# Reordering ScalarE and VectorE in the attention steps, and a gated-product stage with fixed GpSimd turns

**Profile.** One profiled execution on the slowest core, in us unless ns is written; L12 is line 12 of the kernel. 1 busy time (PEld: TensorE's weight loads), 2 busy tenths in 40 slices (PEclk: granted clock), 3 DMA queues, 4 the chain that ended last, 5 costly groups with the idle time before them and its releaser, 6 DMA issues. The chain is left out here.

```text
span 1869.5 us, 26539 instructions
## 1 busy us (share of the span) xinstructions
PE 1504.1 (80%) x7884; PEld 892.7 (48%) x7914; DVE 1394.3 (75%) x2267; ACT 1040.9 (56%) x1877; POOL 532.3 (28%) x344
## 2 busy tenths in 40 slices
PE   0267887877877757999999999967777774799998
PEld 0245555655555433444444444423333331688887
DVE  7658878888788745777777777749999998345444
ACT  1368888888888742222222222258889896333332
POOL 4157676676676520000000000023333332000000
PEclk9888988888988878999999999979999997899999
DMA  3012222223222112333333333238888887788887
GB/s 116 10 40 92 88 89 101 80 92 103 80 92 91 68 79 109 134 136 136 135 135 136 135 136 135 112 128 297 299 297 298 294 299 254 269 312 310 318 320 255
DMA packets 107215, 308.90 MB, mean 165 GB/s; under 512 B 18847, under 2 KB 36774, under 8 KB 107046
## 3 DMA queue, kind: packets, MB, share of 16 engines
q1 hardware_dynamic: 84134, 274.85, 41.1%
q0 software_dynamic: 6144, 16.79, 3.2%
q10 hardware_dynamic: 16896, 16.78, 2.6%
HBM read 156.48 MB, written 151.88 MB: 165 GB/s over the span
## 5 line engine op out<-in xcount | busy, mean ns | idle before, releaser
L840 ACT ACTIVATE gu_up<-gu_ps 128x1024 f32<-128x1024 f32 x96 | 98.3, 1024 | 370.9 <-PE gu_ps L774 370.9
L772 PE MATMUL gu_ps<-xhi,ffn 128*128 (+1 forms) x768 | 291.8, 380 | 15.1 <-DVE xlo L880 15.1
L773 PE MATMUL gu_ps<-xlo,ffn 128*128 (+1 forms) x768 | 291.6, 380 | 0.0
L774 PE MATMUL gu_ps<-xhi,ffn 128*128 (+1 forms) x768 | 291.6, 380 | 0.0
L1242 PE MATMUL dn_ps<-ffn,dn_hi 128*128 128x256 f16 x768 | 210.7, 274 | 40.8 <-DVE dn_lo L1257 40.3
L772 PE MATMUL hd_ps<-xhi,ffn 128*128 (+1 forms) x384 | 148.9, 388 | 85.0 <-ACT hd_gate L1096 71.4
L1243 PE MATMUL dn_ps<-ffn,dn_hi 128*128 128x256 f16 x768 | 210.4, 274 | 0.0
L1244 PE MATMUL dn_ps<-ffn,dn_lo 128*128 128x256 f16 x768 | 210.4, 274 | 0.0
L1219 ACT ACTIVATE dn_int<-dn_prod,factor 128x3072 int16<-128x3072 f32 x32 | 91.3, 2855 | 185.8 <-DMA dn_prod<-prod_scratch 82.5
L1118 POOL TENSOR_SCALAR hd_sigq<-hd_sig 128x1024 uint16<-128x1024 f32 x96 | 113.8, 1186 | 239.1 <-ACT hd_sig L1104 164.2
L599 PE MATMUL ps_v<-x1t,wv 128*128 128x512 f32 x256 | 156.8, 767 | 21.8 <-ACT x1t L508 21.7
(11 more groups left out here) (168 smaller groups left out, 3340.0 us busy)
## 6 DMA issues: line engine op xcount, KB each, us to landing
up_scratch<-gu_up SPq DMA_DIRECT2D x96, 512.0 KB, 2.6
hd_up<-up_scratch SPq DMA_DIRECT2D x96, 512.0 KB, 5.0
prod_scratch<-hd_prod SPq DMA_DIRECT2D x96, 512.0 KB, 3.6
dn_prod<-prod_scratch SPq DMA_DIRECT2D x32, 1536.0 KB, 8.6
h_scratch<-h SPq DMA_DIRECT2D x32, 512.0 KB, 2.6
x2t_scratch<-x2t SPq DMA_DIRECT2D x32, 512.0 KB, 2.7
gu_xin<-x2t_scratch SPq DMA_DIRECT2D x32, 512.0 KB, 4.0
dn_res<-h_scratch SPq DMA_DIRECT2D x32, 512.0 KB, 4.3
```

Source lines behind the costliest of these rows:

```text
L772: pe.matmul(ps[:, i * CH:(i + 1) * CH], wa, hi, start=(h == 0), stop=False)
L773: pe.matmul(ps[:, i * CH:(i + 1) * CH], wa, lo, start=False, stop=False)
L774: mm = pe.matmul(ps[:, i * CH:(i + 1) * CH], wb, hi, start=False, stop=(h == KH - 1))
```

**Timings so far.**

| | before |
|---|---|
| median of 3 runs | 1875.2 us |
| the profiled execution, its own time | 1871.33 us |
| its span in the profile | 1869.5 us |
| mean granted PE clock | 0.931 |
| busy, of the whole span | PE 1504.1, DVE 1394.3, ACT 1040.9, POOL 532.3 us |
| first and last store of h1 (one per chunk) | 150.0 and 690.7 us |
| from 1300 to 1540 us: busy of 240 | DVE 240.00, ACT 216.13, PE 187.97, POOL 79.33 us |

**Computes.**

```python
h = tok(x, expr)                        # gene + expression + position embedding, LayerNorm, gamma, beta   -> h0
x1 = layernorm(h)                       # (h - mean) / sqrt(var + eps), over 256 features
v = x1 @ Wv.T                           # complex rotation, then a running sum over 1024 positions
m = cumsum(v * exp(1j t f))
h = h + real(m * exp(-1j t f)) @ Wo.T   #                                                                   -> h1
x2 = act_qdq(layernorm(h))              # 16-bit quantisation by the largest value of the whole tensor
up, gate = act_qdq(x2 @ Wup.T), act_qdq(x2 @ Wgate.T)
sig = fixed_qdq_u16(sigmoid(gate))
o = act_qdq(act_qdq(gate * sig) * up)
out = h + o @ Wdown.T
```

**Change tried.** In `attend`, ACT squares h0 (chunk `b`) before it normalises x2 (chunk `d`), and normalises x1 before it copies the turned x2 out of the banks. DVE forms the attention inverse and shift in front of all four scans. In `hidden`, ACT takes the sigmoid before it quantises up; GpSimd's turn for unit u waits for DVE's product of the unit before it in the same chunk, not of the same unit in the chunk before; the maxima of all 96 units are kept in a buffer and reduced once at the end.

```diff
 ACT, attend
+                if b:
+                    act.wait_ge(h0_done, b.c + 1)
+                    act.wait_ge(ln_attn.mean_done, b.c + 1)
+                    squared(ln_attn, b, 2, h0[:, b.s4, :, :], ln_attn.mean, 1, 1)
                 if d:
                     wait(act, x2_turned, KH * d.c)
                     normalise(ln_ffn, d, x2, h1[:, d.s2, :, :])
                 if b:
-                    act.wait_ge(h0_done, b.c + 1)
-                    act.wait_ge(ln_attn.mean_done, b.c + 1)
-                    squared(ln_attn, b, 2, h0[:, b.s4, :, :], ln_attn.mean, 1, 1)
+                    wait(act, x1_turned, KH * b.c)
+                    normalise(ln_attn, b, x1, h0[:, b.s4, :, :])
                 if d:
...
                         turned(d, h, x2t[:, d.s2, :, :], x2_turned, x2t_done)
                 if b:
-                    wait(act, x1_turned, KH * b.c)
-                    normalise(ln_attn, b, x1, h0[:, b.s4, :, :])
                     wait(act, v_done, b.c)
 DVE, attend
+                if b:
+                    inverse(ln_attn, b)
+                    shift(ln_attn, b, ln_attn.mean, 1)
                 if c:
...
                         scan(c, 1, h)
-                if b:
-                    inverse(ln_attn, b)
                 if s:
...
-                if b:
-                    shift(ln_attn, b, ln_attn.mean, 1)
 ACT, hidden
+                        act.wait_ge(gate_done, UNITS * m.c + u + 1)
+                        wait(act, sigq_done, UNITS * (m.c - 1) + u + 1)
+                        act.activation(sig[:, u, :], gate[:, u, :], ACT.Sigmoid,
+                                       scale=w.factor[:, G_SCALE:G_SCALE + 1]).then_inc(sig_done, 1)
                         act.wait_ge(up_in[u], 16 * (m.c + 1))
                         wait(act, prod_done, UNITS * (m.c - 1) + u + 1)
                         act.activation(upq[:, u, :], up[:, u, :], ACT.Copy, scale=w.factor[:, U_INV:U_INV + 1])\
                            .then_inc(upq_done, 1)
-                        act.wait_ge(gate_done, UNITS * m.c + u + 1)
-                        wait(act, sigq_done, UNITS * (m.c - 1) + u + 1)
-                        act.activation(sig[:, u, :], gate[:, u, :], ACT.Sigmoid,
-                                       scale=w.factor[:, G_SCALE:G_SCALE + 1]).then_inc(sig_done, 1)
 GpSimd, hidden
                         pool.wait_ge(sig_done, UNITS * m.c + u + 1)
-                        wait(pool, gated_done, UNITS * (m.c - 1) + u + 1)
+                        wait(pool, gated_done, UNITS * m.c + u)
                         pool.sem_inc(pool_turn, 1)
-
                         pool.tensor_scalar(sigq[:, u, :], sig[:, u, :], 65536.0, 1.0, ALU.mult, ALU.mult)\
 DVE, hidden
-                dve.tensor_reduce(unit_max[:, u:u + 1], prod[:, u, :], AX_X, ALU.max,
+                dve.tensor_reduce(unit_max[:, bass.ds(UNITS * c + u, 1)], prod[:, u, :], AX_X, ALU.max,
...
-                        if u == 1:
-                            wait(dve, chunk_done, m.c)
...
-                    if u == 0 and s:
-                        dve.wait_ge(unit_done, UNITS * (s.c + 1))
-                        wait(dve, largest_done, s.c)
-                        dve.tensor_reduce(chunk_max[:, :], unit_max[:, :], AX_X, ALU.max).then_inc(chunk_done, 1)
-                    if u == 1 and s:
-                        dve.wait_ge(chunk_done, s.c + 1)
-                        dve.tensor_tensor(w.largest[:, 5:6], w.largest[:, 5:6], chunk_max[:, :], ALU.max)\
-                           .then_inc(largest_done, 1)
                 if s and not m:
-                    dve.wait_ge(largest_done, NC)
+                    dve.wait_ge(unit_done, UNITS * NC)
+                    dve.tensor_reduce(w.largest[:, 5:6], unit_max[:, :], AX_X, ALU.max).then_inc(largest_done, 1)
+                    dve.wait_ge(largest_done, 1)
```

More of the change, by code:

```diff
@@ L1047, in hidden @@
         prod = sb("hd_prod", [P, UNITS, UW])
-        unit_max = sb("hd_unit_max", [P, UNITS])
-        chunk_max = sb("hd_chunk_max", [P, 1])
+        unit_max = sb("hd_unit_max", [P, UNITS * NC])
         ps = [ctx.enter_context(nc.psum_tensor(f"hd_ps{i}", [P, UW], F32)) for i in range(UNITS)]
@@ L1055, in hidden @@
         prod_done, unit_done = sem("hd_prod_done"), sem("hd_unit_done")
-        chunk_done, largest_done = sem("hd_chunk_done"), sem("hd_largest_done")
+        largest_done = sem("hd_largest_done")
         pool_turn = sem("hd_pool_turn")
```

**Predicted.** The prediction took no single engine to bound attention (ACT, DVE and PE all wait) and saw DVE fully busy in the gated-product stage. It summed 1875.2 - 26 (attention) - 4 (gated) = 1845 us, 8 in 10 between 1826 and 1870.

**After the run.** Run time went down by 2.9%.

| | before | after |
|---|---|---|
| median | 1874.56 us (8 runs) | 1818.11 us (8 runs, 1816.55 to 1822.54) |
| ratio | | 0.9708, 95% interval 0.9696 to 0.9721 |
| the profiled execution, its own time and span | 1871.33, 1869.5 us | 1816.5, 1814.7 us |
| mean granted PE clock | 0.931 | 0.967 |
| first and last store of h1 | 150.0, 690.7 us | 149.9, 640.5 us |

The kernel is 2.9% faster, more than the range of the prediction allowed (1826 to 1870 us). Of the 54.8 us between the spans, 50.1 us lie between the first and last store of h1, 6.0 us in the gated-product stage, and 1.6 us went the other way behind it.

What follows compares the result with a forecast made beforehand.

Steps and rivals of the forecast that it cites:

- 0.8 to 1.0 us per chunk remains, I take 26 us: Attention stage: gain left after a newly closing dependency loop, 25 to 31 us over 31 chunks, taken as 26 us.
- The second ring: Attention stage: loop from squares through root, inverse, scans, back_im and beta addition, 16.3 to 16.7 us per chunk with handovers.
- The pace before: Attention stage of the old kernel: 31 intervals between h1 stores, 150.0 to 690.7 us, 17.44 us each.
- over 2% faster would take rings nearer 16 us: Whole kernel: a little over 2% faster needs dependency loops closing nearer 16 us; chance of over 2% faster 0.36.
- ScalarE's own list: Attention stage: ACT's own work per chunk comes to nearly the same as the 16.3 to 16.7 us dependency loop.
- About 1.5 us per chunk could go: Attention stage, path to the V product: squares fill ACT's 1.08 us idle, PE turns x2 while ACT normalises x1.
- the scans' wait for the root of the squares: Attention stage: scans now wait for ACT's root, closing another loop, so not all of 1.5 us per chunk goes.
- The way to the other side: Attention stage: delayed scans push back_im and h0 out, a step grows to 18.0 us, 1888 us; slower by over 2%: 0.05.
- forecast at 4 us: Gated-product stage: two small operations per chunk leave DVE, 4 to 5 us over 32 chunks; register-addressed maximum may take part back.

**Why the prediction was right in direction and wrong in size.**

**The main cause.** The attention stage gave 50 us, and most of it is TensorE's clock on the V product, the matmuls that form v from x1. Before, TensorE (PE) stood idle 2.77 us in each step while ScalarE normalised x1. Then the granted clock was 0.50 through much of the transposition of x1 and of the V product (4.06 to 5.68 us in the steady part, 4.74 in the mean, in place of 3.70), and VectorE waited for it (50.6 us between 200 and 560 us). After the change the hole is 1.0 to 1.2 us, the clock of this stretch 1.00, and that wait is gone. With the old order of both engines and the hole filled by matmuls whose results are thrown away, 33 of the 50 us came from the clock alone (1838.75 us, 16.6 us a step against 17.66). With the hole opened again, by normalising x1 behind the copies of x2, the whole attention gain went (1863.44 us, no better than the 1865.03 us of the gated-product part alone). The remaining 17 us (507.5 against 490.6 us of stage) are order, at full clock, and they are a difference of two: ScalarE's new order alone, with the hole filled, took the stage to 474.0 us, 33.5 us less, and VectorE's gave 16.6 us back.

The Trainium skill, "TensorE: Matmul & The Clock Gate", Part 1, says that the reduced clock is the default and that activity releases it; the trace agrees (0.50 after the hole, 1.00 again once PE had worked). It also says that the monitor runs freely, not in step with the kernel. With VectorE's order put back, the same hole of 1.94 us stood before a V product of 5.40 us in one step and of 3.70 us in another, which fits that.

**The step that failed** is the term "0.8 to 1.0 us per chunk remains, I take 26 us", the gain of the attention stage. Measured, it was 1.56 us a steady step and 50 us in all. Three things put it off:

- The second ring, which runs from one chunk's squares over the root, the inverse, the scans, GpSimd's back_im, read and beta addition to the next chunk's squares, was drawn rightly, and it is the new pace. But its parts summed to 16.1 us (2.4 + 3.14 + 2.4 + 8.2), and up to 0.6 us of handovers was put on top, while between these parts the trace has only 0.06 to 0.15 us. A steady step took 16.10 us. Without the addition, 17.44 - 16.1 = 1.3 us times 31 would have been 41 us; the prediction itself said that over 2% faster would take rings nearer 16 us.
- The pace before was taken as the mean of all intervals, 17.44 us, and set against a ring of a steady step. The mean holds a last interval of 12.1 us; a steady step took 17.66 us. At the end of the stage the last three steps also shrank, from 56.4 to 48.1 us.
- The clock of 0.89 in the old pace was not read as a price. The prediction has no term for TensorE's clock at all. Yet with the squares early and VectorE's new order kept, and only x1 normalised late, a step stayed at 17.66 us at a clock of 0.89, far above the ring.

ScalarE's own list, which the prediction put at nearly the ring's length, was no second bound: ScalarE was busy 336.77 of 360 us and waited for the beta addition in each step.

**"About 1.5 us per chunk could go" from ScalarE's filled hole and the overlapped turn of x2.** The mechanism was right, and the size hangs on the clock. With the clock held up by extra matmuls in both cases, ScalarE's new order took a step from 16.6 to 15.44 us, 1.2 us less. Without them, and with VectorE's old order kept, it gave 17.04 us a step where the clock fell on the V product, 0.6 us less than before, and 15.36 us where it did not. That the whole change gave 1.56 us a step, near this 1.5, is chance: it is some 1.0 us of clock (17.66 to 16.6), 1.2 us of ScalarE's order, and 0.7 us lost again by VectorE's.

**That the scans' wait for the root of the squares costs something** was right. With VectorE's old order and the clock held up, a step takes 15.44 us and the kernel 1804.08 us, 14 us less than the changed one. So the VectorE move is a loss of 0.66 us a step at full clock; it gains 20 us in the changed kernel (1818.11 against 1837.8 us) because the clock is 1.00 with it and 0.91 without. Its steps show a shorter hole in front of the transposition of x1 (1.1 us against 1.94 to 2.10). What exactly lets the clock fall after 1.94 us in one step and not in another stays open; no run varied it by itself. Nor is the hole all there is to it: near the end of the stage the changed kernel has a hole of 1.19 us before a V product of 5.40 us.

**The way to the other side**, the scans pushed out by ScalarE's root until a step takes 18.0 us and the kernel 1888 us, exists, but not in this change: with the squares of h0 put back behind x2 alone, a step took 18.20 us and the kernel 1880.25 us. There the normalising of x2 stands inside the ring, over 2 us between the beta addition and the squares. ScalarE's early squares are what makes VectorE's early inverse bearable.

**The gated-product stage** was forecast at 4 us. It gave 6.0 us by the two profiles, and alone, with the attention stage as before, a ratio of 0.9955 (0.9932 to 0.9979). VectorE bounds it before and after, the two small operations per chunk are gone, and the register-addressed maximum costs nothing that shows (1205 against 1206 ns).

**What to carry to other kernels.**

Where an engine's product lies on the ring that sets the pace, look at its granted clock in that stretch, and at the hole in front of it: behind the hole of 2.77 us the transposition and the V product took up to 2.9 us longer than at full clock, as much as the hole itself. Some matmuls in the hole, with their results thrown away, price it in one run. The price counts only where TensorE is on the ring: with the squares late, steps with a slow and with a full clock were equally long. Sum a ring from start to start, and put only measured handovers on top. Reordered instructions on two engines are worth testing apart: here one of them is a loss that only holds up the clock, and with the hole filled the old order was faster.

**What the runs showed of the hardware that was not expected.**

- VectorE and GpSimd held each other's operations. A VectorE TENSOR_SCALAR on 128x4 numbers, 139 ns before, took 910 ns (median, up to 2030) in the changed kernel, where it met GpSimd's beta addition on 128x1024, and ended 24 to 31 ns behind it. The other way round, GpSimd's product back_im starts 0.04 to 0.15 us behind VectorE's product back_re of the same size in every kernel here. It takes 3.29 to 3.41 us and ends 2.20 to 2.23 us behind VectorE's, while GpSimd's two additions of that form take 2.33 to 2.39 us and back_re its 1.23 us. The Trainium skill, "GPSIMD Engine Reference", section "8. Key points", says that GpSimd shares its interfaces to SBUF with VectorE, and names instructions in a 2-port mode or with two SBUF inputs as those that contend. The trace agrees for back_re, which has two such inputs; whether the TENSOR_SCALAR, with one, ran in a 2-port mode isn't to be seen in it.
- The first of these holds doesn't set the pace of the changed kernel: behind it VectorE still waits some 0.5 us in each step for ScalarE's root (10.7 us in 22 waits). The second stands in the ring, before and after. I estimate it at 1 us a step, 3.40 less 2.36 us; what a step takes without it was not tried.
- Extra TensorE work made the kernel faster: 12 matmuls a step, whose results are thrown away, took 33 us off the stage, and 8 of them took 34 us off the kernel with VectorE's old order (1837.8 to 1804.08 us).
